# Earlier weight loads, finer waits, paired row halves and groups of three tiles in a two-layer transformer kernel

**Profiler page.** The page is one execution under the profiler, slowest core; times in us unless marked ns, Lnnn a source line. Parts: engine busy times, 40 slices in busy tenths (PEclk is TensorE's granted clock), DMA queues, the critical chain, the costliest instruction groups (busy, mean ns, idle before and its releaser), DMA issues.

```text
span 866.3 us, 13037 instructions
## 1 busy us (share of the span) xinstructions
PE 718.5 (83%) x4421; PEld 566.6 (65%) x4427; DVE 510.5 (59%) x1037; ACT 416.7 (48%) x777; POOL 248.4 (29%) x279
## 2 busy tenths in 40 slices
PE   0799999636999999985989989989996688799974
PEld 0597777425777777875868778778774265566541
DVE  4876675675666666156664564663663333677683
ACT  3523665345555555212575574664674312455552
POOL 2000931222112220342183282372451000122232
PEclk9987999667999999965999999999999789999997
DMA  8546732896675555983001212222425781111000
GB/s 260 200 173 202 256 106 85 294 343 234 206 228 176 167 163 164 332 220 105 2 25 45 63 44 63 63 55 51 130 66 109 246 358 67 50 50 37 13 25 15
DMA packets 82932, 118.90 MB, mean 137 GB/s; under 512 B 41761, under 2 KB 59933, under 8 KB 79297
## 3 DMA queue, kind: packets, MB, share of 16 engines
q1 hardware_dynamic: 79745, 109.71, 39.5%
q0 software_dynamic: 3136, 8.53, 3.7%
HBM read 97.15 MB, written 27.62 MB: 144 GB/s over the span
## 4 chain that ended last, share of the span: by engine, by line
PE 44%; issue 23%; DVE 11%; POOL 9%; ACT 6%; DMA 5%; SPq 1%; ACTq 1%; POOLq 0%; DVEq 0%
PE PS L149 9%; PE PS L151 8%; PE PS L150 8%; POOL wraw L818 6%; PE PS L1225 3%; PE PS L1286 3%; PE PS L1572 2%; DMA fq_raw<-foldq_in 2%; ACT w_hi L871 2%; PE PS L1329 2%; DMA raw<-wkv_in 1%; PE PS L1538 1%; ACT cx_hi L1113 1%; PE PS L1269 1%; PE PS L1318 1%
## 5 line engine op out<-in xcount | busy, mean ns | idle before, releaser
L818 POOL TENSOR_TENSOR wraw<-wraw,rinv 128x361 f32<-128x361 f32 (+1 forms) x104 | 80.8, 790 | 138.9 <-DVE rinv L1786 138.9
L1629 DVE TENSOR_TENSOR w_lo<-w,w_hi 128x1408 fp32r<-128x1408 f32 x40 | 65.0, 1625 | 38.5 <-ACT w_hi L871 38.5
L967 ACT ACTIVATE wraw<-PS,nmx 128x361 f32<-128x361 f32 (+1 forms) x104 | 58.7, 565 | 38.2 <-DVE nmx L1793 30.4
L1793 DVE TENSOR_REDUCE nmx<-PS 128x1 f32<-128x361 f32 (+1 forms) x104 | 55.0, 530 | 33.6 <-PE PS L151 33.6
L846 POOL TENSOR_TENSOR wraw<-gs,us 128x352 f32<-128x352 f32 (+1 forms) x28 | 26.6, 951 | 153.6 <-ACT gs L1141 125.9
L871 ACT CAST w_hi<-w 128x1408 fp32r x40 | 54.7, 1370 | 18.9 <-issue 9.8
L770 POOL DMA_INDIRECT xb<-xn_scratch,rows x20 | 32.7, 1634 | 105.4 <-PE PS L1197 102.3
L149 PE MATMUL PS<-w_hi,xt_hi 128*128 128x352 f32 x160 | 56.7, 355 | 6.2 <-DVE xt_lo L1623 6.0
L1796 DVE TENSOR_TENSOR pt_lo<-PS,pt_hi 128x384 fp32r<-128x384 f32 x96 | 52.3, 547 | 12.0 <-ACT pt_hi L973 11.1
L149 PE MATMUL PS<-pf_hi,cx_hi 128*128 128x512 f32 (+1 forms) x112 | 48.3, 431 | 11.5 <-DVE pf_lo L1964 4.5
L1385 PE MATMUL PS<-ident,wraw 128*128 128x128 f32 x312 | 52.1, 277 | 6.4 <-POOL wraw L818 3.7
(11 more groups left out here) (277 smaller groups left out, 1996.0 us busy)
## 6 DMA issues: line engine op xcount, KB each, us to landing
w<-w_in SPq DMA_DIRECT2D x20, 768.0 KB, 5.6
w<-w_in SPq DMA_DIRECT2D x8, 1408.0 KB, 11.3
fq_raw<-foldq_in SPq DMA_DIRECT2D x6, 1088.0 KB, 7.6
ctx_scratch<-ctxo SPq DMA_DIRECT2D x24, 256.0 KB, 2.1
cx_raw<-tile_scratch SPq DMA_DIRECT2D x6, 1024.0 KB, 4.9
ys_scratch<-yb SPq DMA_DIRECT2D x20, 256.0 KB, 5.6
wraw<-wup_in SPq DMA_DIRECT2D x12, 256.0 KB, 4.3
w1q<-w_scratch SPq DMA_DIRECT2D x1, 2816.0 KB, 11.2
```

The lines of the kernel that those rows point to most:

```text
L818: pool.tensor_tensor(P1[slot][0:rows, 0:NK], P1[slot][0:rows, 0:NK], rinv[0:rows, jj, t:t + 1].broadcast_to((rows, NK)), ALU.mult).then_in ...
L967: act.activation(P1[t % 8][r, 0:NK], PS[r, t % 4, 0:NK], ACT.Exp, bias=nmx[r, jj, t:t + 1], accum_out=rsum[r, jj, t:t + 1]).then_inc(C["ex ...
L1629: dve.tensor_tensor(WL[which][:, :], w12_of(dve_wlo.e, which), WH[which][:, :].bitcast(F32), ALU.subtract) \
L1793: dve.tensor_reduce(nmx[r, jj, t:t + 1], PS[r, t % 4, 0:NK], AX.X, ALU.max, negate=True).then_inc(C["max"], 1)
```

**Starting point.**

| what | value |
|---|---|
| time, median of 3 runs | 866.58 us (866.45 to 871.25) |
| the profiled execution, time / span | 868.13 us / 866.3 us |
| TensorE busy | 718.5 us (83%) |
| VectorE / ScalarE / GpSimd busy | 510.5 / 416.7 / 248.4 us |
| granted clock 357 to 373 us, then 373 to 395 us | 0.99, then 0.50 |
| TensorE busy 500 to 550 us, in the attention loop | 45.70 of 50 us, clock 1.00 |
| last full PV groups, one 128x512 matmul to the next | 0.23 us |
| last context eviction of attention starts | 662.47 us |
| output projection starts | 695.53 us |
| last product on TensorE ends (feed-forward) | 850.94 us |

**Reference program.**

```python
x = x + L0_xattn(...)   # causal, 16 heads of 32
x = x + L0_ffn(...)     # top 2 of 8 experts
# L1_xattn, per head h of 16
q_hk  = (hidden_q @ Wq.T).reshape(b, s, H, K)
q_big = einsum('bshk,hkq->bshq', q_hk, w_kc_q)
q_r   = einsum('bshq,hqr->bhsr', q_big, W_qr)
kv_rope = kv_c * cos + rotate_half(kv_c) * sin
k_r   = einsum('bld,hdr->bhlr', kv_rope, W_kr)
attn  = softmax(einsum('bhsr,bhlr->bhsl', q_r, k_r))
ctx_c = einsum('bhsl,bld->bhsd', attn, kv_rope)
out   = einsum('bhsd,hkd->bshk', ctx_c, w_kc_kv).reshape(b, s, H*K) @ Wo.T
# L1_ffn: gate/up/down with weights and activations rounded to 8 bit steps
```

**Modification.**

- Each of the eight `foldq` loads has a semaphore of its own or its own count, and `pe_fold_m` waits for its own one; three gathers wait for no earlier weighing, since each sequence has its own semaphore. On VectorE the last four weighings stand behind all folds.
- The output fold weights (`foldp`) have seven buffers of their own and are loaded during the last two sequences; the eighth is loaded after the last transpose. The first four heads are folded between the last transposes.
- The second part of the query step does two steps (both halves of the contraction rows) alternately, each half with its place in the array.
- Probabilities are grouped in 3, 3, 3 and 4 tiles, in two buffers, instead of 4, 4, 4 and 1 in three.
- The context of the sequences before the last is moved earlier, the last one's later; the feed-forward weights are loaded ahead of the second context tile. The last two output tiles are added in another order, the last on VectorE.

```diff
-NG = -(-RT // 4)
+NG = RT // 3
...
-        fp_more = [sc_(f"fp_raw{i}", [128, 2, FP]) for i in range(2)]
+        FPR_PLACES = [25600, 41984, 47104, 52224, 58368, 65536, 73728]
...
-        FPR = fp_more + [wraw[:, i * 2 * FP:(i + 1) * 2 * FP].rearrange("p (h n) -> p h n", h=2) for i in range(2)]
+        FPR = [at(f"fp_raw{i}", [128, 2, FP], o) for i, o in enumerate(FPR_PLACES)]
+        FPR.append(wraw[:, 0:2 * FP].rearrange("p (h n) -> p h n", h=2))
...
+        FOLDQ = [C["fq0"]] * 3 + [A["wctx"], A["wwkv"], A["wwq"], A["wwo"], E["consts"]]
...
-                    if t % 4 == 3:
-                        due += [(at + PVLAG + c, 0, ("PV", b, t // 4 * LK + c)) for c in range(LK)]
-                    elif t == RT - 1:
-                        due += [(at + PVLAG + 2, 0, ("PV", b, t // 4 * LK + c)) for c in range(LK)]
+                    if t == RT - 1:
+                        due += [(at + PVLAG + 2, 0, ("PV", b, (NG - 1) * LK + c)) for c in range(LK)]
+                    elif t % 3 == 2 and t // 3 < NG - 1:
+                        due += [(at + PVLAG + c, 0, ("PV", b, t // 3 * LK + c)) for c in range(LK)]
...
+        def group_cols(g):
+            return ROWS - 384 * g if g == NG - 1 else 384
...
             def load_foldp(i):
-                if 2 <= i < 4:
-                    wait(sp, C["pt"], RT * B)
-                wait(sp, O["pf"], 2 * (i - 3))
-                sp.dma_start(FPR[i % 4][:, :, :], foldp_d[i]).then_inc(O[f"fp{i % 4}"], 16)
+                if i == 0:
+                    sp.wait_ge(C["prl"], 12 * (B // 2))
+                elif i >= 4:
+                    sp.wait_ge(O[f"fp{i % 4}"], 16)
+                if i == NP1 - 1:
+                    sp.wait_ge(C["pt"], RT * B)
+                sp.dma_start(FPR[i][:, :, :], foldp_d[i]).then_inc(O[f"fp{i % 4}"], 16)
...
-                    if b > 0:
+                    if 0 < b < B - 1:
                         move(b - 1, (4 * g, 4 * g + 4), MOVED)
-            stored(B - 1)
-            move(B - 1, (0, NH0), MOVED_LAST)
+                    elif b == B - 1 and g < 2:
+                        move(b - 1, (8 * g, 8 * g + 4), MOVED)
+                        move(b - 1, (8 * g + 4, 8 * g + 8), MOVED)
+                    if b == B - 2:
+                        load_foldp(g)
+                    elif b == B - 1 and g < 3:
+                        load_foldp(4 + g)
...
-            load_foldp(2)
-            load_foldp(3)
+            load_foldp(NP1 - 1)
             load_ctx(0)
-            for i in range(4, NP1):
-                load_foldp(i)
-            load_ctx(1)
             sp.wait_ge(C["pv"], NG * B)
             sp.dma_start(W1Q[:, :, :], w1_scratch).then_inc(FFNW, 16)
...
-            for n in range(2, NTT):
+            for n in range(1, NTT):
                 load_ctx(n)
+                if n == 2:
+                    stored(B - 1)
+                if n in (2, 3):
+                    move(B - 1, (8 * (n - 2), 8 * (n - 1)), MOVED_LAST)
...
-            elif i < 5:
-                pe.wait_ge(C["fq1"], 32)
             else:
-                pe.wait_ge(C["fq2"], 48)
+                pe.wait_ge(FOLDQ[i], 32 if i < NP1 - 1 else 48)
...
+            if k >= 4 and k % 2:
+                return
...
-                c = k - 4
-                wait(pe, C["prl"], 12 * q + c // 2 + 1)
-                r = slice(c % 2 * R1, (c % 2 + 1) * R1)
-                for h in range(2):
-                    m = c // 2 * 2 + h
-                    last = mm3(pe, bank[:, h * 2 * T:(h + 1) * 2 * T], WKH[r, m, :], WKL[r, m, :], QRH[r, m, :], QRL[r, m, :],
-                               True, True)
-            last.then_inc(C["pr"], 1)
+                heads = range(k - 4, k - 2)
+                wait(pe, C["prl"], 12 * q + (k - 4) // 2 + 1)
+                for m in heads:
+                    for w, x in ((WKH, QRH), (WKH, QRL), (WKL, QRH)):
+                        for half in range(2):
+                            r = slice(half * R1, (half + 1) * R1)
+                            last = pe.matmul(PS[:, (k + half) % 4, (m - k + 4) * 2 * T:(m - k + 5) * 2 * T], w[r, m, :], x[r, m, :],
+                                             start=(x is QRH and w is WKH), stop=(w is WKL), tile_position=(half * R1, 0))
+                            if m == heads[-1] and w is WKL:
+                                last.then_inc(C["pr"], 1)
...
+                if kind == "last" and what == "PT" and dn == 0 and t >= RT - 4:
+                    pe_fold_p(pe, t - RT + 4)
...
-            for h in range(NH0):
-                i, j = h // 2, h // 2 % 4
...
+            for h in range(4, NH0):
+                pe_fold_p(pe, h)
...
+            weigh(0)
+            dve_fold(dve, 4, 0)
...
+            dve_fold(dve, 7, 3)
+            for b in range(4, B):
+                weigh(b)
...
+                if n == NTT - 1:
+                    dve_out(n - 1, 1 - j)
...
-                dve_out(n, j)
+                if n < NTT - 2:
+                    dve_out(n, j)
...
+            dve_out(NTT - 1, (NTT - 1) % 2)
+            dve.wait_ge(F["y"], NTT)
+            r = tokens(NTT - 1)
+            dve.tensor_tensor(XT[0:r, NTT - 1, :], XT[0:r, NTT - 1, :], Y2[(NTT - 1) % 2][0:r, :], ALU.add).then_inc(OUTS_READY, 1)
```

More of the change, by code:

```diff
@@ L302, in build_kernel @@
         ctxo = [sc_(f"ctxo{i}", [128, 512]) for i in range(2)]
[L303 to L306, removed]
-        fp_more = [sc_(f"fp_raw{i}", [128, 2, FP]) for i in range(2)]
+        PTH = [sc_(f"pt_hi{i}", [128, LK, ROWS - 384 * (NG - 1)], F32R) for i in range(2)]
+        PTL = [sc_(f"pt_lo{i}", [128, LK, ROWS - 384 * (NG - 1)], F32R) for i in range(2)]
+        FPR_PLACES = [25600, 41984, 47104, 52224, 58368, 65536, 73728]
         pc.close()
@@ L375, in build_kernel @@
         sc_scratch = nc.dram_tensor("sc_scratch", [2, 2 * FI + D], F32, kind="Internal").ap()
-        C = sems("c", "fq0 fq1 fq2 m msb nf nfh nfl kr krh krl cs kvz kv0 kv1 rot kvr "
+        C = sems("c", "fq0 m msb nf nfh nfl kr krh krl cs kvz kv0 kv1 rot kvr "
                       "knh knl ktp kth ktl pr prh prl s max exp inv nrm pt pth ptl pv ctxo st0 st1")
@@ L381, in build_kernel @@
         LN = sems("ln", "stats moments var std rstd xn xnt hi lo")
-        W = sems("w", "yg0 yg1 yg2 max sc ldn0 ldn1 scst lt0 lt1 mul mag sub st")
+        W = sems("w", "yg0 yg1 yg2 yg3 yg4 yg5 max sc ldn0 ldn1 scst lt0 lt1 mul mag sub st")
         F = sems("f", "xn xscale inv mag sub xt xev gps ups gs silu us h hmax hscale hinv hmag "
@@ L392, in build_kernel @@
         FFNW = C["kr"]
+        OUTS_READY = A["oh"]
         XSTORED, XLOADED, MOVED, MOVED_LAST = A["x2"], A["x"], E["w12"], W["scst"]
-        YGS = [W[f"yg{i}"] for i in range(3)] + [E["xs0"], E["xs1"]]
-        YGS_FROM = [0] * 3 + [16 * NBLK // 2] * 2
+        YGS = [W[f"yg{i}"] for i in range(3)] + [E["xs0"], E["xs1"]] + [W[f"yg{i}"] for i in range(3, 6)]
+        YGS_FROM = [0] * 3 + [16 * NBLK // 2] * 2 + [0] * 3
+        FOLDQ = [C["fq0"]] * 3 + [A["wctx"], A["wwkv"], A["wwq"], A["wwo"], E["consts"]]
         XS, W3S = [E["xs0"], E["xs1"]], [E["w30"], E["w31"]]
@@ L462, in earlier, with group_of @@
             return t - ring if t >= ring else max(u for u in range(RT) if u % ring == t) - RT
+        def group_of(t):
+            return min(t // 3, NG - 1)
+        def group_cols(g):
+            return ROWS - 384 * g if g == NG - 1 else 384
         def tile_rows(t):
@@ L613, in _ @@
             for k in range(3, 5):
-                sp.dma_start(FQR[k][:, :, :], foldq_d[k]).then_inc(C["fq1"], 16)
+                sp.dma_start(FQR[k][:, :, :], foldq_d[k]).then_inc(FOLDQ[k], 16)
             store_block(NBLK - 2)
@@ L617, in _ @@
             for k in range(5, NP1):
-                sp.dma_start(FQR[k][:, :, :], foldq_d[k]).then_inc(C["fq2"], 16)
+                sp.dma_start(FQR[k][:, :, :], foldq_d[k]).then_inc(FOLDQ[k], 16)
             sp.dma_start(cosr[:, :, :], cos_d).then_inc(C["cs"], 16)
@@ L637, in load_foldp @@
             def load_foldp(i):
-                if 2 <= i < 4:
-                    wait(sp, C["pt"], RT * B)
-                wait(sp, O["pf"], 2 * (i - 3))
-                sp.dma_start(FPR[i % 4][:, :, :], foldp_d[i]).then_inc(O[f"fp{i % 4}"], 16)
-            sp.wait_ge(C["nf"], NP1)
+                if i == 0:
[5 more added lines that the diff above has]
+                sp.dma_start(FPR[i][:, :, :], foldp_d[i]).then_inc(O[f"fp{i % 4}"], 16)
             for j in range(2):
                 sp.wait_ge(E[f"ys{j}"], 16 * NBLK // 2)
-            load_foldp(0)
-            load_foldp(1)
             def store_ctx(n, g):
-                cols = min(512, ROWS - g * 512)
+                cols = group_cols(g)
                 wait(sp, C["ctxo"], NG * n + g + 1)
                 dst = ctx_scratch[n] if isinstance(n, int) else ctx_scratch[bass.ds(n, 1)].rearrange("o p r -> (o p) r")
-                sp.dma_start(dst[:, g * 512:g * 512 + cols], ctxo[g % 2][:, 0:cols]).then_inc(C[f"st{g % 2}"], 16)
```

(96 more changed lines are left out.)

**Effect.** Faster: a run takes 4.3% less time than it did.

The changed kernel took 829.81 us (median of 4 runs, 828.22 to 831.85), against 867.0 us before: a ratio of 0.9568 (95% interval 0.954 to 0.9595), some 37 us faster, at the span of 828.9 us in the profiled execution. The forecast was 822 us.

The account below looks back on a forecast made before the run. TensorE was taken to bound the attention loop (45.70 of 50 us busy), with waits for weights around it. Terms 12 + 5 + 6 + 20 + 1.5, about 44 us gained, gave 822 us, range 808 to 842.

Parts of the forecast that it names:

- The query fold: Query fold before attention: a wait per load removes the 4.21 us gap and half clock; 12 us gained, not 18.
- The step that failed: Query fold: with folds ending near 377 instead of 395 us, the weighing waits for gathers, so 12 us count, not 18.
- The loop: Attention loop: 5 us from dropping nine 64-column matmuls per sequence, 6 us from running half-array matmuls in pairs.
- The failed step for the pairs: Query step: 48 half-array matmuls at 0.11 us each, pairs save up to 2.6 us per step; 6 us over four.
- The groups' term: Attention loop: nine 64-column matmuls vanish per sequence, columns unchanged; some 0.9 us for each of 8 sequences, 5 us counted.
- After attention: Last eviction to projection: weights in place and four heads folded early leave about 13 of 33 us; 20 us gained.
- The end: End of the kernel: gives 1 to 2 us, entered in the sum as 1.5 us.
- The other side: Early fold loads and feed-forward weights delay context in one queue, projection late at half clock: 870 us; slower given 0.02.

**Why the prediction was right, and where its terms were off.**

The kernel became 37 us faster, mainly through three parts of about the same size. Putting back the output fold's late loads and the context moves in front of them cost 14.2 us (844.01 against 829.81 us); the groups of three tiles alone, in the kernel before, gained 13.8 us (852.19 against 865.97 us); putting back the shared waits at the query fold cost 10.9 us (840.7 us). The paired row halves count 0.5 us (830.29 us without them). The parts add up to 39.4 us, close to the 37 us, but this is partly chance: they were taken from different kernels and overlap. Of the groups' 13.8 us, 2.8 lie in the last two sequences, where the early folds take them back; and the 10.9 us of the shared waits were measured with VectorE's new order, in which late folds cost more than in the old one. That order, and the gathers that no longer wait for an earlier weighing, were not tried by themselves. The forecast of 822 us, with 44 us gained, had the direction and the places right and the size of several terms wrong.

**The query fold, forecast 12 us, measured 7.0 us.** The step that removing the shared wait would take away the gap and keep the clock was right: with the shared waits back, TensorE idled 5.22 us and then worked at a granted clock of 0.50, and the folds ended at 393.2 instead of 378.4 us. The step that failed is the reason given for the rest, that the weighing (VectorE's sum over the gathered expert rows) then waits for the gathers. For the most part it was VectorE's own chain. The change put four weighings of some 2.2 us behind the last fold's eviction where there had been two, and VectorE was busy 13.31 of the 14 us from 380 to 394 us. With three of the fold's loads left out, the gathers landed in 4.1 instead of 10.6 us and no weighing waited for one, but the normalisation gained only 1.9 us, no more than this stage varies, and the time stood at 829.39 us. The gathers are not far behind, though: the last one was issued at 378.8 us and none landed in less than 8.0 us, while the last weighing started at 390.4 us. So of some 15 us by which the folds became shorter, 7 us arrived; the other 7.6 us are TensorE's longer wait for VectorE, 16.26 us where it had been 8.62 us. The clock that had been kept was lost there: it was 0.50 from 380 to 394 us.

**The loop, forecast 11 us, measured 11.6 us: the sum right by luck.** Five of these were forecast for the groups of three tiles and six for the paired row halves; one was too small and the other too large. The groups gave nearly all: alone they brought the loop from 62.86 to 59.24 us per two sequences, and the pairs then only to 58.89 us. The failed step for the pairs is that all 48 half-array matmuls of a query step cost 0.11 us each, so that pairing saves 2.6 us. Neighbouring steps on different rows already ran side by side in part: the 48 took 42 slots before, 36 with the groups alone and 24 with the pairs. And the 1.15 us of TensorE's work that the pairs still saved per query step ran mostly into waits for VectorE's evictions (0.35 us arrived). The Trainium skill says this of such tiles, in "TensorE: Matmul & The Clock Gate", Part 3, "The mechanism": tiles of the array on different row groups overlap. The trace agrees, with two matmuls recorded together every 0.11 us where the program interleaved them, and for part of the matmuls where it only put the steps side by side. The groups' term was too small, since it counted columns only, 0.9 us per sequence of which 5 us in all. What it left out is the place of the products: 2.8 of the 3.62 us per two sequences were gained in the stretch at the end of the query step, where the long products had stood between its steps. An estimate from the spacings in the two traces gives 0.7 us for six slots fewer, 0.7 us for the columns and 0.4 us for waits; the rest of the 2.8 us is open, and no run tried order and columns apart.

**After attention, forecast 20 us, measured 14.2 us.** The cause was right, and the weights and the queue in front of them both count: 6.3 us for late loads alone, 14.2 us with the moves of the context in front of them too. About half of the 6.3 us is the wait itself; the other half is the clock, which was 0.53 behind it, so that the same part of the fold took 10.82 instead of 7.98 us. Two sizes of the forecast were off. The stretch before was 31.2 us, not 33 us, because the last, small eviction came after the one that was read. And a head of the output fold was taken as 0.6 us, the mean of the 18 records in the chain before (10.68 us, part of it at a clock of 0.56), while each head has two records: 0.86 us from head to head at full clock. Twelve heads therefore take 10 us instead of 7. The Trainium skill, in "FP8 and Floating Point Precision", "TensorE Precision Notes", gives four passes for a full float32 product. The trace agrees: 0.86 us per 512-column head against 0.23 us for one 512-column matmul of a product that is split into three. Folding four heads early was also not free. From the seventh sequence's score maximum to the last context eviction 46.79 us passed with it, against 43.88 us in the kernel with the groups alone; with the early folds kept and most loads late it was 46.3 and 46.8 us, so the early loads do not explain it.

**The end, forecast 1.5 us, measured about 3 us.** From the last product to the end of the span 3.55 us pass in the changed kernel, against 5.36 us in the kernel before, since the last output tile is added on VectorE: 1.8 us. The term left out what the other order does ahead of that product: TensorE waits 2.93 us for VectorE before the last tile's transposes, where it had waited 4.31 us (also in the kernel with the groups alone). Together these are 3.2 of the 3.4 us after the projection's start.

**The other side did not come.** The case feared was that loads in one queue hold up the context, for a time of 870 us. The feed-forward weights did stand ahead of the second context tile, which landed 10.16 us after its issue; whether they delayed it was not tried. But the tile's low part was ready at 674.6 us, when the last matmul of the first projection had just ended (674.3 us), so it cost at most some 0.3 us.

**What to carry to other kernels.**

Before a wait is priced, follow the other engine that stands behind it: removing a wait of TensorE only pays as far as VectorE's serial work allows, and work that is moved behind that point is paid for there. A wait can cost more than its length, where the clock is low behind it. A transfer that is late may be late because of what stands in its queue, so move the queue's other entries as well as the load. And look whether matmuls on different row halves already start together before interleaving them; where long products stand between such steps, their place may be worth as much as their columns (here the two were not separated).

**What the runs showed of the hardware.**

- Half-array matmuls of 64 rows ran side by side in part without interleaving: without the pairs two are recorded together at 540.09 and 540.20 us, and the 48 of a query step take 36 slots of 0.11 us; interleaved in pairs they take 24.
- Idle gaps of 4.2 and 5.2 us on TensorE were followed by a granted clock of 0.50 (1.2 GHz), and the clock stayed there for over 20 us in which TensorE was more than 90% busy (20.22 of 22 us with the shared waits put back). The same step of the fold, 16 matmuls, took 3.62 us there and 1.95 us at full clock. With no gap the clock was 1.00 throughout the fold.
- With late loads for the output fold, TensorE went on at a granted clock of 0.53 after a wait of 5.37 us, and 18 records of the fold took 10.82 us; at a clock of 1.00 they took 7.98 us.
- In the changed kernel the last down product, 11 matmuls of 512 columns, took 4.88 us at a granted clock of 0.50, shortly after 2.93 us in which TensorE waited for VectorE; the product before it took 2.55 us. In the kernel before it took 4.75 us, after a wait of 4.31 us.
